# Value products of a decoder layer's attention in groups of eight heads in place of four, with full-width turns

## The chip, the cores and the metric

The kernel runs on one core of one Trainium2 chip. The metric is device time in microseconds of one execution, the median over the runs. A core has TensorE (matrix products and transposes, results in PSUM banks of 128x512 float32), VectorE, ScalarE, GpSimd, and SyncE, from which DMAs are issued. They work beside each other and meet by semaphores.

## What is computed

A decoder layer over x of 32 batches x 256 tokens x 256 features, in float32: multi-query attention (16 heads of 16, one shared key and value head), then a recurrent, gated cross mixer, then a feed-forward product with int8 weights.

```
h = layernorm(x)
q = (h @ wq + bq) as 16 heads of 16;  k = h @ wk + bk;  v = h @ wv + bv      # k, v: one head
x = x + softmax(q k^T / sqrt(256)) v  (all heads) @ wo + bo
h = layernorm(x);  r_t = decay * r_(t-1) + ctx_t * ctx_t;  inp = (h * r) @ Wi.T + bi
gate = sigmoid(inp @ Wg.T + bg);  state = tanh((gate*state + (1-gate)*inp) @ A.T + inp @ Bm.T)
x = x + state @ Wo.T + bo2
h = layernorm(x);  x = x + quantised(h) @ weight_int8.T * scales + bias
```

The change touches only the attention line. It does the same arithmetic in another grouping.

## The kernel before, in words

The program has three phases: slots (attention and all that the recurrence needs ahead of time), until about 922 us; the 256 steps of the recurrence, until about 1240 us; the feed-forward part. The change lies in the slots, and in three constants around them.

**Slots.** A slot is one turn of `body(s)` on every engine. Seven stages run in it at once on seven different batches: `LN, QKV, MAXES, MAXROW, SCORES, TAIL, GATE`, each one slot behind the other, so that batch b is in QKV in slot b+1 and in TAIL in slot b+5. There are 38 slots with work. Within a slot the order on each engine is written out by hand as 16 steps. Each step has, on TensorE, one product of scores for the exponentials (L531, batch in SCORES, 512 columns into `sbank`) and one pair for the maxima (L543, batch in MAXES, into `mbank`); on ScalarE an exponential of 128x512 into `prob`; on VectorE a maximum over 128x512 (L955) into `mx`. Both banks are doubled, so TensorE may be at most two steps ahead of ScalarE (`probs_ready`) and of VectorE (`max_taken`).

Between the steps stands everything else, at fixed places on TensorE: the turn (transposes) of xhat in step 0 (L489), the product for q in step 2, the turn of the maxima in step 2 (L562), the turn of xn in step 3, keys and values in step 4 (L573), the turn of attn in step 5, Wi in step 6 (L497), wo in step 7 (L596), the turn of V in step 8 (L602), Wg in step 10, the turn of ctx in step 11, Bm and A in steps 12 and 14 (L629). The turns of xhat, maxima, xn, attn, V and ctx share one bank, `tbank`, in the order `T_ORDER`; each waits until the one before it was read out. After the turn of xn that reader is VectorE's `gated` (L969, step 4), which multiplies the turned xn with r.

**Value products.** The softmax is not divided before the product with V: `vst` holds V beside a column of ones, so that a product gives both the weighted values and the sum. A head needs 32 columns of the array (16 values, the ones), so four heads lie side by side, as four column tiles of 32, and the 16 heads are done in four groups `k4`. For each group: `weigh` (L510) makes eight products (two key halves, four heads) into `pvbank`, when its four exponentials are there; `pv_copy` on ScalarE copies 128x256 to `pvs` one step later; `turn_heads` (L518) turns it back in two transposes into `hbank`, two steps after `weigh`; VectorE takes the reciprocals of the sums (`heads_sums`, L892) and multiplies (`heads_scaled`, L901), two operations of 128x64, into `attn`. `pvbank` and `hbank` are the halves of one bank, and `H_ORDER` makes every step of the cycle wait for the one before. Groups 0, 1, 2 are weighed in steps 5, 9, 13 of their batch's SCORES slot, group 3 in step 1 of the next slot (TAIL). `attn` is complete after group 3, and is turned in step 5.

**Keys.** k is split into bfloat16 parts by VectorE in six steps `k_step` (slot steps 6 to 11). They end in two tiles: `ka` (96 rows, for the maxima) and `kb`, a copy of `ka` with a 97th row of ones (for the scores, where that row meets the negated maximum).

**xhat.** VectorE normalises the next batch in step 14 (L920, two halves; by then L955, the two scans L1006 of step 13 and L955 again have run), and TensorE turns it in step 0 of the next slot. GpSimd adds bias rows to `xres` (L327, two operations, after xn is ready in step 12, and L307, two more, for the next slot).

Of the kernel before, what the change touches and what calls it, by code (L numbers as in the profile page):

```python
# [14 lines left out]
P = 128  # L15
# [27 lines left out]
H_ORDER = [("pv", TAIL, 4, 3), ("heads", TAIL, 4, 3), ("pv", SCORES, 4, 0), ("heads", SCORES, 4, 0),  # L43
           ("pv", SCORES, 4, 1), ("heads", SCORES, 4, 1), ("pv", SCORES, 4, 2), ("heads", SCORES, 4, 2)]
# [70 lines left out]
def bass_decoder_layer(nc, x, ctx_in, wq, bq, wk, bk, wv, bv, wo, bo, Wi, bi, Wg, bg, A, Bm, Wo, bo2, decay,  # L115
                       w8, wscale, bias, row_masks, out):
    with ExitStack() as st:
# [43 lines left out]
        prob = pool[:, 8192:12288].rearrange("p (r k h q) -> p r k h q", r=2, k=KD, h=4)  # L161
# [10 lines left out]
        ka = sb("ka", [P, RING, S], BF16)  # L172
# [4 lines left out]
        pvs = sb("pvs", [P, S])  # L177
        rsum = sb("rsum", [P, KD, 4])
# [32 lines left out]
        mbank, sbank, pvbank, tbank = bank[0:2], bank[2:4], bank[4][:, 0:S], bank[5]  # L211
        hbank = bank[4][:, S:2 * S]
# [32 lines left out]
        def bank_reader(order, s, i):  # L245
# [7 lines left out]
            return V("const_set"), 3  # L253
# [22 lines left out]
        def wait_alone(eng, *waits):  # L276


            waits = [(at, value if isinstance(value, int) else eng.compute_val(value)) for at, value in waits]
            eng.wait_ge(V("const_set"), 3)  # L280
            for at, value in waits:
                wait(eng, at, value)

        @block.gpsimd
        def _(pl):
# [11 lines left out]
            pl.wait_ge(V("const_set"), 3)  # L297
# [170 lines left out]
        def _(pe):  # L468
            pe.wait_ge(V("const_set"), 3)
# [31 lines left out]
            def weigh(s, stage, k4, i):  # L501

                r = s.ring(stage)
                pe.wait_ge(V("probs_ready"), s.count(stage, STEPS, 4 * k4 + 4))
                if k4 == 0:
# [8 lines left out]
            def turn_heads(s, stage, k4, i):  # L514
                pe.wait_ge(V("pv_copied"), s.count(stage, 4, k4 + 1))
                bank_free(pe, H_ORDER, s, i)
                for m in range(KD):
                    ins = pe.transpose(hbank[:, m * P:(m + 1) * P], pvs[:, m * P:(m + 1) * P], ident[:, :])  # L518
                ins.then_inc(V("t_heads"), 1)

            def body(s):
                for step in range(STEPS):
                    if s.active(SCORES):

                        r, k4, kt, pair = s.ring(SCORES), step // 4, step % 4 // 2, step % 2
                        if step == 0:
                            pe.wait_ge(max_loaded[r], s.ring_count(SCORES, 32))
                            pe.wait_ge(V("k_steps"), s.count(SCORES, 6, 6))
                        wait(pe, V("probs_ready"), s.count(SCORES, STEPS, step - 1))
                        h = 4 * k4 + 2 * pair  # L530
# [3 lines left out]
                    if s.active(MAXES):  # L534

                        r = s.ring(MAXES)
                        if step == 0:
                            pe.wait_ge(q_loaded[r], s.ring_count(MAXES, 96))
                            pe.wait_ge(V("k_steps"), s.count(MAXES, 6, 5))
                        wait(pe, V("max_taken"), s.count(MAXES, STEPS, step - 1))  # L540
                        m, h = step // 8, 2 * (step % 8)
                        for e in range(2):
                            ins = pe.matmul(mbank[step % 2][:, e * S:(e + 1) * S], qx[0:MROW, r, h + e, m * P:(m + 1) * P],  # L543
                                            ka[0:MROW, r, :], start=True, stop=True)
# [5 lines left out]
                    if step == 1 and s.active(TAIL):  # L550
                        weigh(s, TAIL, 3, 0)
                    if step == 2:
# [6 lines left out]
                        if s.active(MAXROW):  # L559
                            pe.wait_ge(V("max_taken"), s.count(MAXROW, STEPS, STEPS))  # L560
                            bank_free(pe, T_ORDER, s, 1)
                            pe.transpose(tbank[0:32, 0:P], mx[:, s.ring(MAXROW, 2), :], ident[:, :]).then_inc(V("t_max"), 1)  # L562
                    if step == 3:
                        if s.active(TAIL):
                            turn_heads(s, TAIL, 3, 1)
# [10 lines left out]
                    if step == 5:  # L576
                        if s.active(SCORES):
                            weigh(s, SCORES, 0, 2)
                        if s.active(TAIL):
                            pe.wait_ge(V("heads_ready"), s.count(TAIL, 4, 4))  # L580
                            bank_free(pe, T_ORDER, s, 3)
                            turn4(attn, V("t_attn"))
# [566 lines left out]
```

## Time and profile before

| | |
|---|---|
| median of 3 runs | 1358.52 us (1358.23 to 1359.02) |
| the profiled execution | 1359.26 us, its span 1357.4 us |
| 0 to 180 us, slots filling up | granted TensorE clock 0.86 of full |
| 180 to 808 us, steady slots | clock 1.00; TensorE busy 625.56 of 628 us, VectorE 504.20, ScalarE 376.40, GpSimd 198.13 |
| 808 to 922 us, slots emptying | clock 1.00; TensorE 106.12 of 114 us, VectorE 64.50 |
| 922 to 1240 us, recurrence | clock 0.95; TensorE 261.34 of 318 us |

A matrix product's record lasts from its start until its result is there, so records overlap, and busy TensorE is not TensorE at its peak: what an operation costs TensorE is read from its start to the start of the next. A float32 product of 128x256 leaves two records. A row of the timeline may merge several records of one kind ("x8"); its time then runs from the first start to the last end.

### The profile page before, as it was taken

The numbers are of one execution on the slowest core, as the hardware profiler recorded it, in microseconds if no ns is written. First come the engines' busy times: TensorE is split into PE (matmuls) and PEld (weight loads), VectorE is DVE, ScalarE is ACT, GpSimd is POOL, SyncE is SP. The second block draws the span as 40 slices with busy tenths as digits, with TensorE's granted clock in tenths as the row PEclk, the third lists the DMA queues.
The fourth block names the chain that finished last, engine by engine and source line by source line (L and its number), as shares of the span: only waits on it lengthen the run. The fifth ranks groups of instructions, "written<-read, shape, count | busy, mean of one in ns | idle before, by whom it ended". The sixth has DMA issues, their size and how long they took to land.

```text
span 1357.4 us, 32897 instructions
## 1 busy us (share of the span) xinstructions
PE 1188.8 (88%) x12281; PEld 865.6 (64%) x12281; DVE 984.8 (73%) x3371; ACT 617.0 (45%) x1481; POOL 338.7 (25%) x491
## 2 busy tenths in 40 slices
PE   3668999999999999999999999987888888888653
PEld 2335666776777666676667766665666766767542
DVE  2756788788778778878877877545888887888543
ACT  1235555655655655565565565642222222222441
POOL 1112233323224233332322422220111111111600
PEclk7888999999999999999999999997999999999897
DMA  6453455355445446545444543101111211111122
GB/s 125 69 91 68 87 98 113 75 105 97 98 96 96 106 87 98 113 76 103 95 100 95 95 101 67 64 32 44 57 54 51 57 52 53 56 50 48 53 102 98
DMA packets 151236, 109.55 MB, mean 81 GB/s; under 512 B 13862, under 2 KB 146982, under 8 KB 151078
## 3 DMA queue, kind: packets, MB, share of 16 engines
q1 hardware_dynamic: 149088, 107.33, 37.0%
q8 instruction: 99, 1.62, 0.5%
q14 instruction: 59, 0.48, 0.1%
q10 hardware_dynamic: 1990, 0.12, 0.1%
HBM read 69.39 MB, written 37.75 MB: 79 GB/s over the span
## 4 chain that ended last, share of the span: by engine, by line
PE 72%; DVE 11%; DMA 8%; ACT 4%; issue 3%; SPq 0%; POOL 0%; ACTq 0%; DVEq 0%; POOLq 0%
PE bank L497 13%; PE bank L681 10%; PE bank L510 9%; PE bank L531 9%; PE bank L629 8%; PE bank L543 8%; DMA out_dram<-xres 5%; PE bank L489 5%; DVE uh L1072 4%; PE bank L596 4%; ACT xres L737 3%; PE bank L518 2%; PE bank L573 2%; DVE ln L1048 2%; DMA pool<-q_parts 1%
## 5 line engine op out<-in xcount | busy, mean ns | idle before, releaser
L955 DVE TENSOR_REDUCE mx<-bank 128x2 f32<-128x512 f32 x512 | 345.5, 681 | 186.9 <-PE bank L543 183.1
L737 ACT ACTIVATE pool<-bank 128x512 f32<-128x512 f32 x512 | 305.6, 599 | 314.1 <-PE bank L531 308.7
L543 PE MATMUL bank<-ka,pool 96*128 96x256 bf16 x1024 | 200.1, 277 | 36.9 <-DMA pool<-q_parts 25.5
L531 PE MATMUL bank<-pool,kb 97*128 97x512 bf16 x512 | 197.0, 387 | 0.3 <-ACT pool L737 0.3
L543 PEld LDWEIGHTS bank<-ka,pool 96*128 96x128 bf16 x1024 | 99.3, 100 | 128.1 <-DMA pool<-q_parts 27.0
L737 ACT ACTIVATE xres<-bank 128x64 f32<-128x64 f32 x256 | 57.1, 223 | 255.3 <-PE bank L681 255.3
L681 PE MATMUL bank<-uh,Apart 128*128 128x32 f16 x3072 | 120.3, 179 | 53.9 <-DVE uh L1072 49.1
L681 PEld LDWEIGHTS bank<-uh,Apart 128*128 128x128 bf16 x3072 | 95.1, 97 | 101.6 <-DVE uh L1072 101.1
L510 PE MATMUL bank<-pool,vst 128*32 128x256 f32 x2048 | 138.8, 388 | 5.2 <-DVE attn L901 1.9
L650 PE MATMUL bank<-WoT,xres 128*128 128x128 f32 x512 | 118.9, 319 | 0.0
L312 POOL TENSOR_TENSOR qres<-qf,qpart 128x512 f32<-128x512 f32 x32 | 37.1, 1159 | 281.7 <-ACT qpart L737 281.7
L1072 DVE TENSOR_TENSOR uh<-attn,xres 128x64 f16<-128x64 f32 x256 | 57.8, 226 | 63.5 <-ACT xres L737 63.4
L681 PE MATMUL bank<-ul,Apart 128*128 128x32 f16 x2048 | 94.7, 179 | 0.0
L510 PEld LDWEIGHTS bank<-pool,vst 128*32 128x32 f32 x2048 | 56.3, 109 | 56.1 <-issue 23.6
L337 POOL TENSOR_SCALAR ln<-ln 128x1 f32<-128x1 f32 x64 | 15.3, 239 | 291.0 <-DVE ln L1050 291.0
L320 POOL TENSOR_SCALAR ln<-ln 128x2 f32<-128x2 f32 x64 | 14.1, 220 | 278.9 <-DVE ln L914 278.9
L531 PEld LDWEIGHTS bank<-pool,kb 97*128 97x128 bf16 x512 | 50.0, 98 | 51.1 <-issue 37.4
L650 PEld LDWEIGHTS bank<-WoT,xres 128*128 128x128 f32 x512 | 81.2, 201 | 0.0
L1077 DVE TENSOR_TENSOR ul<-u,uh 128x32 f16<-128x32 f32 x512 | 75.4, 189 | 0.0
L1074 DVE TENSOR_TENSOR u<-attn,xres 128x32 f32<-128x32 f32 x512 | 73.5, 185 | 0.0
L327 POOL TENSOR_TENSOR xres<-xres,bo_row 128x256 f32<-128x256 f32 x64 | 70.6, 1124 | 10.2 <-DVE xn L920 9.2
L681 PEld LDWEIGHTS bank<-ul,Apart 128*128 128x128 bf16 x2048 | 69.3, 97 | 0.0
(128 smaller groups left out, 2219.4 us busy)
## 6 DMA issues: line engine op xcount, KB each, us to landing
pool<-q_parts SPq DMA_DIRECT2D x192, 128.0 KB, 5.0
q_parts<-qpart SPq DMA_DIRECT2D x32, 384.0 KB, 2.7
xin<-in_x_dram SPq DMA_DIRECT2D x32, 256.0 KB, 3.0
xres<-in_x_dram SPq DMA_DIRECT2D x32, 256.0 KB, 3.1
cin<-in_ctx_dram SPq DMA_DIRECT2D x32, 256.0 KB, 3.7
x_rows<-xres SPq DMA_DIRECT2D x32, 256.0 KB, 2.1
drive_rows<-drive SPq DMA_DIRECT2D x32, 256.0 KB, 2.2
cin<-drive_rows SPq DMA_DIRECT2D x64, 128.0 KB, 3.7
```

The source lines that it names most:

```text
L497: ins = pe.matmul(dst[:, m * S:(m + 1) * S], w[:, k, m * P:(m + 1) * P], act[:, k, :], start=(k == 0), stop=(k == KD - 1))
L510: ins = pe.matmul(pvbank[32 * j:32 * (j + 1), :], vst[:, r, kt, :], prob[:, k4 % 2, kt, j, :], start=(kt == 0), stop=(kt == KD - 1), skip_ ...
L531: pe.matmul(sbank[step % 2][:, :], kb[0:MROW + 1, r, kt * P:(kt + 1) * P], qx[0:MROW + 1, r, h:h + 2, :], start=True, stop=True).then_inc( ...
L543: ins = pe.matmul(mbank[step % 2][:, e * S:(e + 1) * S], qx[0:MROW, r, h + e, m * P:(m + 1) * P], ka[0:MROW, r, :], start=True, stop=True)
L629: ins = pe.matmul(dbank[1][:, m * D:(m + 1) * D], act[:, k, m * P:(m + 1) * P], w[:, k, :], start=(act is inp and m == 0 and k == 0), stop ...
L650: ins = pe.matmul(sbank[c % 2][:, half * P:(half + 1) * P], state[:, c % 4 // 2, k, c % 2 * P:(c % 2 + 1) * P], WoT[:, k, half * P:(half + ...
L681: ins = pe.matmul(acc[:, m], Apart[:, w, k, m * P:(m + 1) * P], rhs[:, q % 2, k, :], start=False, stop=(rhs is ul and k == KD - 1 and w == ...
L737: act.activation(dst, src, func, **kw).then_inc(V(signal), 1)
L955: dve.tensor_reduce(mx[:, s.ring(MAXES, 2), H * m + h:H * m + h + 2], mbank[step % 2][:, :].rearrange("p (e q) -> p e q", e=2), AX_X, ALU. ...
L1072: dve.tensor_tensor(uh[:, j], g, last, ALU.mult).then_inc(V("u_high"), 1)
L1074: dve.tensor_tensor(u[:, j, k], g[:, k], last[:, k], ALU.mult).then_inc(V("u_full"), 1)
L1077: dve.tensor_tensor(ul[:, j, k], u[:, j, k], uh[:, j, k], ALU.subtract).then_inc(V("u_low"), 1)
```

## The change

- Groups of eight heads in place of four: `H_ORDER` has two entries of each kind; `weigh` makes 16 products into the whole bank, at steps 9 (heads 0 to 7, SCORES) and 1 (heads 8 to 15, TAIL); steps 5 and 13 lose theirs. `pv_copy` copies 128x512, in steps 10 and 2. `turn_heads` has four transposes, in steps 11 and 3; steps 7 and 15 lose theirs. VectorE's reciprocal covers 16 sums, its two products 128x128 each, in steps 11 and 3. `prob` is twice as large.
- The step order of the scores runs over eight heads of one key half and then of the other.
- V is turned as 128 rows (the whole of `kf`) in place of its own 16, and the maxima as 128 rows of `mx` in place of 32 (the rest is set to zero once, at the start).
- One key tile: the row of ones is added in the first `k_step`, `kb` serves both products, `ka` and the sixth `k_step` go.

```diff
-H_ORDER = [("pv", TAIL, 4, 3), ("heads", TAIL, 4, 3), ("pv", SCORES, 4, 0), ("heads", SCORES, 4, 0),
-           ("pv", SCORES, 4, 1), ("heads", SCORES, 4, 1), ("pv", SCORES, 4, 2), ("heads", SCORES, 4, 2)]
+H_ORDER = [("pv", TAIL, 2, 1), ("heads", TAIL, 2, 1), ("pv", SCORES, 2, 0), ("heads", SCORES, 2, 0)]
...
-        mx = sb("mx", [P, 2, 32])
+        mx = sb("mx", [P, 2, P])
...
+            pl.memset(mx[:, :, :], 0.0).then_inc(V("const_set"), 1)
...
-                for kt in range(KD):
-                    for j in range(4):
-                        ins = pe.matmul(pvbank[32 * j:32 * (j + 1), :], vst[:, r, kt, :], prob[:, k4 % 2, kt, j, :],
-                                        start=(kt == 0), stop=(kt == KD - 1), skip_group_check=True)
+                for e in range(2):
+                    for kt in range(KD):
+                        for j in range(4):
+                            ins = pe.matmul(hbank[32 * j:32 * (j + 1), e * S:(e + 1) * S], vst[:, r, kt, :],
+                                            prob[:, g, kt, 4 * e + j, :], start=(kt == 0), stop=(kt == KD - 1),
+                                            skip_group_check=True)
...
-                for m in range(KD):
-                    ins = pe.transpose(hbank[:, m * P:(m + 1) * P], pvs[:, m * P:(m + 1) * P], ident[:, :])
+                for n in range(2 * KD):
+                    ins = pe.transpose(hbank[:, n * P:(n + 1) * P], pvs[:, n * P:(n + 1) * P], ident[:, :])
...
-                        r, k4, kt, pair = s.ring(SCORES), step // 4, step % 4 // 2, step % 2
+                        r, g, kt, pair = s.ring(SCORES), step // 8, step % 8 // 4, step % 4
...
-                            ins = pe.transpose(tbank[:, m * HD:(m + 1) * HD], kf[MROW:MROW + HD, 0, m * P:(m + 1) * P],
-                                               ident[MROW:MROW + HD, MROW:MROW + HD])
+                            ins = pe.transpose(tbank[:, m * P:(m + 1) * P], kf[:, 0, m * P:(m + 1) * P], ident[:, :])
...
-                copy(pvs[:, :], pvbank, "pv_copied")
+                copy(pvs[:, :], hbank[:, :], "pv_copied")
...
-                    dve.tensor_scalar(kf[:, 1, :], kf[:, 0, :], masks[:, 0:1], None, ALU.mult).then_inc(V("k_steps"), 1)
+                    dve.tensor_scalar(kf[:, 1, :], kf[:, 0, :], masks[:, 0:1], masks[:, 3:4], ALU.mult, ALU.add)\
+                       .then_inc(V("k_steps"), 1)
...
-                if n == 5:
-                    wait(dve, V("scores_ready"), s.count(QKV, STEPS, -3 * STEPS))
-                    ins = dve.tensor_scalar(kb[:, r, :], ka[:, r, :], masks[:, 3:4], None, ALU.add)
...
-                    stage, k4 = {3: (TAIL, 3), 7: (SCORES, 0), 11: (SCORES, 1), 15: (SCORES, 2)}.get(step, (None, None))
-                    heads = k4 is not None and s.active(stage)
+                    stage, g = {3: (TAIL, 1), 11: (SCORES, 0)}.get(step, (None, None))
+                    heads = g is not None and s.active(stage)
```

How the work stands on the engines in a steady slot, at the three places where it matters. TensorE, steps 4 and 5, before: keys and values (L573), the scores (L531) and the pair for the maxima (L543) of step 5, the product of group 0, the turn of attn.

```order
L573 MATMUL bank<-xhatT,wkv_sb 128x256 [waits drive_ready]
L573 MATMUL bank<-xhatT,wkv_sb 128x256
L531 MATMUL bank<-pool,kb 128x512 [waits probs_ready]
L543 MATMUL bank<-ka,pool 128x256 [waits max_taken]
L543 MATMUL bank<-ka,pool 128x256
L510 MATMUL bank<-pool,vst 32x256 [waits heads_ready,v_ready,probs_ready]
L510 MATMUL bank<-pool,vst 32x256 x7
L489 MATMUL bank<-ident,attn 128x128 [waits gated,heads_ready]
L489 MATMUL bank<-ident,attn 128x128 x3
```

The same place now:

```order
L573 MATMUL bank<-xhatT,wkv_sb 128x256 [waits drive_ready]
L573 MATMUL bank<-xhatT,wkv_sb 128x256
L531 MATMUL bank<-pool,kb 128x512 [waits probs_ready]
L543 MATMUL bank<-kb,pool 128x256 [waits max_taken]
L543 MATMUL bank<-kb,pool 128x256
L487 MATMUL bank<-ident,attn 128x128 [waits gated,heads_ready]
L487 MATMUL bank<-ident,attn 128x128 x3
```

The product has left; the turn of attn, with its two waits, stands directly behind the scores of step 5. TensorE, steps 12 to 14, before: Bm, the scores of step 13, the product of group 2, the scores of step 14, A.

```order
L629 MATMUL bank<-BmT,inp 128x256 x3
L531 MATMUL bank<-pool,kb 128x512 [waits probs_ready]
L543 MATMUL bank<-ka,pool 128x256 [waits max_taken]
L543 MATMUL bank<-ka,pool 128x256
L510 MATMUL bank<-pool,vst 32x256 [waits heads_ready,probs_ready]
L510 MATMUL bank<-pool,vst 32x256 x7
L531 MATMUL bank<-pool,kb 128x512 [waits probs_ready]
L543 MATMUL bank<-ka,pool 128x256 [waits max_taken]
L543 MATMUL bank<-ka,pool 128x256
L629 MATMUL bank<-AT,mix 128x256 [waits mixed]
```

The same place now:

```order
L620 MATMUL bank<-BmT,inp 128x256 x3
L531 MATMUL bank<-pool,kb 128x512 [waits probs_ready]
L543 MATMUL bank<-kb,pool 128x256 [waits max_taken]
L543 MATMUL bank<-kb,pool 128x256
L531 MATMUL bank<-pool,kb 128x512 [waits probs_ready]
L543 MATMUL bank<-kb,pool 128x256 [waits max_taken]
L543 MATMUL bank<-kb,pool 128x256
L620 MATMUL bank<-AT,mix 128x256 [waits mixed]
```

Two steps of scores now follow each other with nothing between them. VectorE, steps 13 to 0, before: maximum, scans, maximum, xhat, maximum, heads of group 2, gate.

```order
L955 TENSOR_REDUCE mx<-bank 128x2 [waits max_scores]
L1006 SCALAR_TENSOR_TENSOR rT<-decay_c,csq 128x256 [waits d_inp,csq_ready]
L1006 SCALAR_TENSOR_TENSOR rT<-decay_c,csq 128x256
L955 TENSOR_REDUCE mx<-bank 128x2 [waits max_scores]
L920 TENSOR_SCALAR xhat<-xin,ln 128x256 [waits ln1_rstd,t_xhat]
L920 TENSOR_SCALAR xhat<-xin,ln 128x256
L955 TENSOR_REDUCE mx<-bank 128x2 [waits max_scores]
L892 RECIPROCAL rsum<-bank 128x8 [waits t_heads]
L901 TENSOR_TENSOR attn<-bank,rsum 128x64 [waits sums_inv]
L901 TENSOR_TENSOR attn<-bank,rsum 128x64
L1013 TENSOR_SCALAR gate<-th 128x512
```

The same place now:

```order
L939 TENSOR_REDUCE mx<-bank 128x2 [waits max_scores]
L990 SCALAR_TENSOR_TENSOR rT<-decay_c,csq 128x256 [waits d_inp,csq_ready]
L990 SCALAR_TENSOR_TENSOR rT<-decay_c,csq 128x256
L939 TENSOR_REDUCE mx<-bank 128x2 [waits max_scores]
L905 TENSOR_SCALAR xhat<-xin,ln 128x256 [waits ln1_rstd,t_xhat]
L905 TENSOR_SCALAR xhat<-xin,ln 128x256
L939 TENSOR_REDUCE mx<-bank 128x2 [waits max_scores]
L997 TENSOR_SCALAR gate<-th 128x512
```

Up to xhat the queue is the same; the heads behind the maximum of step 15 are gone.

## Rows read from the trace of the kernel before

**Rows 1.** The page: busy time, share of the span and instructions of the engines
```profile
PE 1188.8 (88%) x12281; PEld 865.6 (64%) x12281; DVE 984.8 (73%) x3371; ACT 617.0 (45%) x1481; POOL 338.7 (25%) x491
```
**Rows 2.** Groups by form, then one line's durations (min/median/max, first and last start), 180 to 820 us
```profile
L901 DVE TENSOR_TENSOR attn<-bank,rsum 128x64 f32<-128x64 f32 x196 | 34.6, 218 | 1.7
...
L920 DVE TENSOR_SCALAR xn<-xres,ln 128x256 f32<-128x256 f32 x48 | 17.5, 407 | 0.0
...
L489 PE MATMUL bank<-ident,xhat x100: 272/273/332, 180.3 to 808.0; 128*128 128x128 f32 x100
```
**Rows 3.** Timeline of TensorE (start, us, ...), first half of a slot
```profile
415.52 0.66 PE L489 MATMUL bank<-ident,xhat 128*128 128x128 f32 x4
...
416.24 0.38 PE L543 MATMUL bank<-ka,pool 96*128 96x256 bf16 x2
416.72 1.07 PE L510 MATMUL bank<-pool,vst 128*32 128x256 f32 x16
417.72 0.39 PE L531 MATMUL bank<-pool,kb 97*128 97x512 bf16 x1
...
419.90 0.27 PE L562 MATMUL bank<-ident,mx 128*32 128x128 f32 x1
420.01 0.38 PE L531 MATMUL bank<-pool,kb 97*128 97x512 bf16 x1
...
421.32 0.38 PE L543 MATMUL bank<-ka,pool 96*128 96x256 bf16 x2
...
423.94 0.66 PE L489 MATMUL bank<-ident,attn 128*128 128x128 f32 x4
```
**Rows 4.** Timeline of TensorE, second half of the slot before it
```profile
403.08 0.38 PE L543 MATMUL bank<-ka,pool 96*128 96x256 bf16 x2
403.39 0.29 PE L602 MATMUL bank<-ident,kf 16*128 16x16 f32 x2
403.62 0.39 PE L531 MATMUL bank<-pool,kb 97*128 97x512 bf16 x1
...
408.65 0.38 PE L543 MATMUL bank<-ka,pool 96*128 96x256 bf16 x2
408.87 1.89 PE L629 MATMUL bank<-BmT,inp 128*128 128x256 f32 x8
...
410.82 0.38 PE L543 MATMUL bank<-ka,pool 96*128 96x256 bf16 x2
411.13 1.07 PE L510 MATMUL bank<-pool,vst 128*32 128x256 f32 x16
```
**Rows 5.** Timeline of VectorE, the same two halves
```profile
409.61 0.66 DVE L955 TENSOR_REDUCE mx<-bank 128x2 f32<-128x512 f32 x1
...
411.43 0.69 DVE L955 TENSOR_REDUCE mx<-bank 128x2 f32<-128x512 f32 x1
412.03 1.76 DVE L1006 TENSOR_TENSOR_SCAN rT<-decay_c,csq 128x256 f32<-128x256 f32 x2
...
414.29 1.18 DVE L920 TENSOR_SCALAR xhat<-xin,ln 128x256 f32<-128x256 f32 x2
...
421.76 0.68 DVE L955 TENSOR_REDUCE mx<-bank 128x2 f32<-128x512 f32 x1
422.36 0.68 DVE L969 TENSOR_TENSOR rT<-bank,rT 128x512 f32<-128x512 f32 x1
```
**Rows 6.** Timeline of GpSimd: the first slot that has this addition, and a steady one
```profile
91.10 1.41 POOL L307 TENSOR_TENSOR xres<-xres,bo_row 128x256 f32<-128x256 f32 x2
...
411.00 2.24 POOL L327 TENSOR_TENSOR xres<-xres,bo_row 128x256 f32<-128x256 f32 x2
413.20 1.79 POOL L307 TENSOR_TENSOR xres<-xres,bo_row 128x256 f32<-128x256 f32 x2
```
**Rows 7.** Timeline of TensorE, last slot with value products
```profile
898.30 1.07 PE L510 MATMUL bank<-pool,vst 128*32 128x256 f32 x16 [0.78 <-DVE attn L901]
...
901.75 0.63 PE L489 MATMUL bank<-ident,attn 128*128 128x128 f32 x4 [0.94 <-DVE rT L969]
```

More of the change, by code:

```diff
@@ L575, in body @@
                         ins.then_inc(V("d_kv"), 1)
[L576 to L582, printed above, removed]
+                    if step == 5 and s.active(TAIL):
+                        pe.wait_ge(V("heads_ready"), s.count(TAIL, 2, 2))
+                        bank_free(pe, T_ORDER, s, 3)
+                        turn4(attn, V("t_attn"))
                     if step == 6 and s.active(GATE):
@@ L586, in body @@
                         dense(dbank[1], WiT, rT, V("d_inp"))
-                    if step == 7:
-                        if s.active(SCORES):
-                            turn_heads(s, SCORES, 0, 3)
-                        if s.active(TAIL):
-                            pe.wait_ge(V("attnT_ready"), s.count(TAIL, 1, 1))
-                            bank_free(pe, D0_ORDER, s, 1)
-                            for m in range(KD):
-                                for k in range(KD):
-                                    ins = pe.matmul(dbank[0][:, m * D:(m + 1) * D], attnT[:, k, m * P:(m + 1) * P],
-                                                    wo_sb[:, k, :], start=(k == 0), stop=(k == KD - 1))
-                            ins.then_inc(V("d_wo"), 1)
+                    if step == 7 and s.active(TAIL):
+                        pe.wait_ge(V("attnT_ready"), s.count(TAIL, 1, 1))
+                        bank_free(pe, D0_ORDER, s, 1)
+                        for m in range(KD):
+                            for k in range(KD):
+                                ins = pe.matmul(dbank[0][:, m * D:(m + 1) * D], attnT[:, k, m * P:(m + 1) * P],
+                                                wo_sb[:, k, :], start=(k == 0), stop=(k == KD - 1))
+                        ins.then_inc(V("d_wo"), 1)
                     if step == 8 and s.active(QKV):
@@ L617, in body @@
                             turn4(cin[:, s.ring(TAIL, 2)], V("t_ctx"))
-                    if step == 13 and s.active(SCORES):
-                        weigh(s, SCORES, 2, 6)
                     if step in (12, 14) and s.active(GATE):
@@ L633, in body @@
                             ins.then_inc(V("d_drive"), 1)
-                    if step == 15 and s.active(SCORES):
-                        turn_heads(s, SCORES, 2, 7)
             slots(pe, body, turn_weights)
@@ L758, in turned_weights, with pv_copy @@
                 act.wait_ge(V("bg_halved"), 1)
[L760 to L763 removed]
+            def pv_copy(s, stage, g):
+                act.wait_ge(V("pv_ready"), s.count(stage, 2, g + 1))
+                wait(act, V("t_heads"), s.count(stage, 2, g))
+                copy(pvs[:, :], hbank[:, :], "pv_copied")
             def body(s):
@@ L767, in body @@
                     if s.active(SCORES):
-                        k4, kt, pair = step // 4, step % 4 // 2, step % 2
+                        g, kt, pair = step // 8, step % 8 // 4, step % 4
                         act.wait_ge(V("scores_ready"), s.count(SCORES, STEPS, step + 1))
-                        if step % 4 == 0:
-                            wait(act, V("pv_ready"), s.count(SCORES, 4, k4 - 1))
-                        copy(prob[:, k4 % 2, kt, 2 * pair:2 * pair + 2, :],
+                        if step % 8 == 0:
+                            wait(act, V("pv_ready"), s.count(SCORES, 2, g - 1))
+                        copy(prob[:, g, kt, 2 * pair:2 * pair + 2, :],
                              sbank[step % 2][:, :].rearrange("p (h q) -> p h q", h=2), "probs_ready", ACT.Exp,
@@ L832, in body @@
                         copy(csq[:, :, :].rearrange("p k q -> p (k q)"), tbank[:, :], "csq_ready", ACT.Square)
-                    if step == 14 and s.active(SCORES):
-                        pv_copy(s, SCORES, 2)
                     if step == 15 and s.active(GATE):
```

109 lines of the change are left out of this document (52 added, 57 removed).

## The prediction

> **What bounds the kernel now.** I read the page's busy shares first: TensorE 88%, VectorE 73%, so neither is full over the whole program [rows 1]. The change touches only the slots (32 of them per stage), so I looked for their length. The transposes of xhat open every slot and never miss one: 100 records, four a slot, between 180.3 and 808.0 us, which is 25 slots or 24 steps of 26.14 us [rows 2]. The 26 steady slots are therefore half of the time, and the question is what closes this loop of 26.14 us.
>
> The timeline of TensorE for one slot shows it working end to end, except at three kinds of place. First, the products with `vst` (L510) cost more than their streaming. The pair of L543 ahead of one starts at 410.82 and the product at 411.13, 0.31 us later, where the same pair ahead of a dense product takes 0.22 (408.65 to 408.87) [rows 4]; so 0.09 is lost on entering. Inside, 416.72 to 417.72 is 1.00 us for 16 records that run four abreast [rows 3]; four abreast stream 256 columns in about 0.216 (the eight records of L629 start at 408.87 and are through 0.22 ahead of the pair at 410.82, after 1.73: 0.216 each), four such groups are 0.864, and about 0.14 goes on filling and leaving. A product of four heads costs 1.09 in all, 0.23 of it fixed. Second, the transposes of V, 16 rows high: 403.08 to 403.39 to 403.62 is 0.09 of entering and 0.23 for two [rows 4]. Third, two waits on VectorE: xhat, at the head of the slot, and the wait for the heads of the last group ahead of the product in step 1, where the entering gap is 0.26 in place of 0.09 (the L543 pair before it, from 416.24, streams for 0.22, the product starts at 416.72) [rows 3].
>
> The timeline of VectorE says who closes the loop. In the second half of the slot it is busy without a pause: the maximum of step 12 at 409.61, that of step 13 at 411.43, two scans from 412.03, the maximum of step 14, and the two halves of xhat from 414.29 to 415.47 [rows 5]. TensorE starts turning xhat at 415.52 [rows 3], 0.05 later. So the loop is: TensorE from the turn of xhat to the scores of step 13, then VectorE's maximum 13, scans, maximum 14, xhat, and back. At step 13 the two engines are close to a tie: the L543 pair ends at 410.82 + 0.38 = 411.20, could be read at 411.24, and is read at 411.43. The slack is 0.19 us.
>
> **The change, leg by leg of that loop** (times are those of the slot of before; shifts are against it).
>
> *Turn of xhat to the turn of attn.* The wait for heads before the product of step 1 goes, as the heads of the first group are done at step 11: -0.17. The product holds eight heads: four more groups of 0.216, +0.86. The turn in step 3 has four transposes in place of two; one costs 0.11 (the maxima's single one, 419.90 to 420.01 [rows 3]): +0.22. So step 4's pair starts at 421.32 + 0.91 = 422.23 and is read from 422.65. The product of step 5, which began 1.00 ahead of the turn of attn, at 422.94, is gone, so TensorE wants to turn attn at 422.85 + 0.91 = 423.76. But that turn must also wait until the turned xn has left its bank (`gated`, L969). VectorE does that after the maximum of step 4: 0.60 (421.76 to 422.36) and then 0.68 [rows 5], so 422.65 + 0.60 + 0.69 = 423.94, and TensorE starts at 423.99. Before it started at 423.94. **The whole saving of the product at step 5 (1.09) is eaten**: 0.91 by the bigger steps ahead of it, 0.23 by a new wait on `gated`. Shift +0.05. The heads operations lie just inside this: transposes ready at 421.79, reciprocal 0.2, two products; they now take 128 elements each in place of 64. Twice the elements costs between nothing more and twice 0.218 [rows 2]; by the reduction of 512 elements in 0.69 [rows 5] against 64 in 0.218 an element is 1 ns, so I take +0.07 each, and VectorE is free at 422.58, 0.07 before it is needed.
>
> *Turn of attn to the scores of step 13.* The turn in step 7 goes, -0.22. The transposes of V take 128 rows in place of 16, two at 0.11 in place of 0.31: -0.09. The product in step 9 has eight heads, +0.86; the turn in step 11 four transposes, +0.22. Sum +0.77, with the 0.05 above +0.82. The product that goes at step 13 (another 1.09) and the turn of step 15 (0.22) lie behind this point, where VectorE decides; they buy nothing. The pair of step 13 is ready at 411.24 + 0.82 = 412.06 in place of 411.43, after the slack is used: +0.63.
>
> *Maximum 13 to xhat.* Here VectorE and GpSimd take turns. GpSimd's addition of 128x256 takes 0.70 each where VectorE does nothing of the kind (two in 1.41 at 91.10), but 2.24 for two from 411.00 and 1.79 from 413.20 [rows 6]; the scans take 1.76 for two, and the two halves of xhat 1.18 [rows 5], where xn, the same operation, takes 0.41 each [rows 2], overlapping by 0.09. Each waits for the other to finish an operation: the second scan and the first half of xhat lose about 0.47 and 0.45. By the Trainium skill, SBUF — State Buffer, section "SBUF: two separate sides", VectorE and GpSimd share one port pair under an exclusive lock and the loser is blocked for the whole instruction; the trace agrees, with 1.18 for two where two free ones would take 0.73. GpSimd starts when xn is ready, after the maximum of step 12. That one's scores come at 408.65 + 0.38 + 0.04 + 0.82 = 409.89, against 409.61 now: +0.28 only, as VectorE's queue gave it 0.54 of slack (it loses the copy of the key tile, 0.15, and gains 0.13 in the heads). So GpSimd runs 0.35 earlier against the scans: its second addition starts at 412.34 and holds the ports until about 413.04, when the first scan, from 412.66, has waited 0.35. The second scan waits as now, the maximum of step 14 ends 0.9 later than now (xhat would begin at 415.19), but GpSimd's fourth addition is then over and the first half of xhat no longer waits, -0.45. xhat is ready at +0.45 in place of +0.63.
>
> The loop is **26.14 + 0.45 = 26.6 us**. TensorE's own work falls by about 0.7 a slot and its idle time rises by more. 26 slots: +11.7. In the first three slots with scores VectorE is not full and some of the products' 0.23 shows: -1, an estimate. In the last four, TensorE has little to hide the chain behind: from the product at 898.30 to the turn of attn at 901.75 it waits again and again, the last time 0.94 for the very L969 that I expect in every slot [rows 7], and it grows by 0.86, by up to 0.2 for the copy of 512 columns, by 0.22 and 0.14, 1.4 in all. Taken whole once and in part in the three slots before: +2.5, bounds +1 and +5. A further memset at the start lies beside the loads: nothing; without that cover it is below 0.5. Sum +13.2. The profiled execution took 1359.26 for its span of 1357.4; the median of the runs is 0.74 lower, 1358.52, so **1371.8 us**.
>
> **Rivals.**
> *TensorE is the bound and keeps what it saves.* Then a slot loses 2 x 0.23, the wait of 0.17, 0.09 for V and 0.06 where a turn directly behind a product starts slowly: 0.78, or 26 x 0.78 = 20, **1338 us**. For it: TensorE has hardly a gap in the steady slot. Against: the slack of 0.19 at step 13 and the start on xhat 0.05 behind VectorE. It wins only if VectorE's leg from the maximum of step 12 shortens by over 1 us. Chance 0.06.
>
> *The ports give back more than they take.* Both losses, 0.47 and 0.45, could vanish and no new one come: then a slot is 26.14 + 0.63 - 0.92 = 25.85, 26 x -0.29 + 1.5 = -6, **1352 us**. It decides once the alternation returns more than 0.63 instead of my 0.18. Against: GpSimd still has four additions between xn and xhat and VectorE has three operations of this kind there. Chance 0.07, and 0.05 that it comes out level, within 0.2%.
>
> *Every narrow tile costs a drain.* The maxima are turned through 32 columns; if that cost what the product's entering and leaving cost, about 0.19, widening it to 128 would save it on the loop: +0.26 a slot, 6.8 + 1.5, **1367 us**. Against: it starts at 419.90 and the next at 420.01, 0.11 with no gap. The Trainium skill, TensorEngine Tiling (Array Packing), section "Key Properties", says that changing the tiling mode drains the engine; the rows of V and of the products agree (0.09 ahead of each), this row does not. Chance 0.10.
>
> *The heads or the ports cost more.* If the two heads operations double (0.22 each more), `gated` and the maximum of step 12 are later by 0.3 each and a slot is about 0.9 longer: **1383 us**. Chance 0.10.
>
> **How the numbers follow.** The forecast with a per-slot loss of 0.25 to 0.7 us, 1366 to 1378, has 0.62. Slower by over 0.2% (2.7 us, about what can be told from no change): 0.62 + 0.10 + 0.10 = 0.82. Same 0.05, faster 0.13. The range must leave out at most 0.2: it takes the forecast, the drain rival and the lower half of the last, 1361 to 1380.
>
> **What would show it.** In the profile after: transposes of xhat 26.5 to 26.7 apart; a product of eight heads 1.87 from its start to the next matmul; idle time of TensorE ahead of the turn of attn, released by L953 (`gated`), near 0.2 a slot; TensorE waiting 0.6 or more at step 0 for a maximum and for xhat; V's transposes without a gap; VectorE with idle time ahead of the maxima of steps 11 to 13. Slots below 26.14 would make it wrong, and so would a turn of attn that starts behind the scores of step 5 at once.

## The result and the profile after

The changed kernel takes 1378.01 us (median of 4 runs, 1377.01 to 1379.17) against 1358.38 us beside it (1356.67 to 1359.02): a ratio of 1.0139, 95% interval 1.0126 to 1.0152. It is **slower by 19.6 us**, where 13.3 were forecast; the time lies 2 us inside the upper end of the stated range, 1361 to 1380.

The page of the profile after, busy shares and then the chain that ended last by engine. TensorE's share of the chain was 72% before and VectorE's 11%:

```profile
PE 1177.0 (86%) x12281; PEld 873.3 (63%) x12281; DVE 975.8 (71%) x3147; ACT 616.8 (45%) x1417; POOL 338.2 (25%) x492
PE 59%; DVE 21%; DMA 9%; issue 5%; ACT 4%; SPq 1%; POOL 0%; ACTq 0%; DVEq 0%; POOLq 0%
```

TensorE is busy for 11.8 us less than in [rows 1] and the program is longer: it waits more. The slot's length, from one line's durations (min/median/max, then first and last start, 180 to 800 us):

```profile
L487 PE MATMUL bank<-ident,xhat x96: 272/273/332, 179.9 to 795.7; 128*128 128x128 f32 x96
```

96 records are 24 turns of four; the last record starts about 0.4 behind the first of its turn, so a slot is (795.7 - 179.9 - 0.4)/23 = **26.76 us**, against 26.14 in [rows 2] (26.13 by the starts themselves). Every slot length below is read in this way. The profiled spans are 1357.4 and 1375.7 us, 18.3 apart: -1.0 until the seventh slot, 25 steps x 0.62 = +15.5 in the steady slots, +3.2 from there to the last product with A, +0.6 in all that follows.

The timeline of TensorE after, one slot (start, us, engine, line, operation; in brackets idle time and releaser). It answers to [rows 3, 4]:

```profile
393.99 0.66 PE L487 MATMUL bank<-ident,xhat 128*128 128x128 f32 x4 [0.18 <-DVE xhat L905]
...
400.70 0.38 PE L543 MATMUL bank<-kb,pool 96*128 96x256 bf16 x2
...
402.00 0.38 PE L543 MATMUL bank<-kb,pool 96*128 96x256 bf16 x2
402.56 0.63 PE L487 MATMUL bank<-ident,attn 128*128 128x128 f32 x4 [0.17 <-DVE rT L953]
...
407.80 0.38 PE L596 MATMUL bank<-ident,kf 128*128 128x128 f32 x2
408.02 0.38 PE L531 MATMUL bank<-pool,kb 97*128 97x512 bf16 x1
...
408.55 1.93 PE L509 MATMUL bank<-pool,vst 128*32 128x256 f32 x32
410.41 0.39 PE L531 MATMUL bank<-pool,kb 97*128 97x512 bf16 x1
...
416.29 0.38 PE L543 MATMUL bank<-kb,pool 96*128 96x256 bf16 x2
...
420.19 0.38 PE L543 MATMUL bank<-kb,pool 96*128 96x256 bf16 x2 [0.70 <-DVE mx L939]
420.75 0.66 PE L487 MATMUL bank<-ident,xhat 128*128 128x128 f32 x4 [0.18 <-DVE xhat L905]
```

Three waits on VectorE are to be seen that TensorE did not have, or had shorter: on `gated` ahead of the turn of attn, on the maximum of step 14 and on xhat at the head of the slot. The product of eight heads takes 1.86 (1.87 forecast), V's two transposes 0.22.

The timeline of VectorE, the same slot, and that of GpSimd; they answer to [rows 5, 6]:

```profile
401.12 0.69 DVE L939 TENSOR_REDUCE mx<-bank 128x2 f32<-128x512 f32 x1
401.73 0.68 DVE L953 TENSOR_TENSOR rT<-bank,rT 128x512 f32<-128x512 f32 x1
...
413.23 0.69 DVE L939 TENSOR_REDUCE mx<-bank 128x2 f32<-128x512 f32 x1 [0.29 <-PE bank L543]
...
414.67 0.66 DVE L939 TENSOR_REDUCE mx<-bank 128x2 f32<-128x512 f32 x1
...
416.71 0.69 DVE L939 TENSOR_REDUCE mx<-bank 128x2 f32<-128x512 f32 x1
417.32 2.15 DVE L990 TENSOR_TENSOR_SCAN rT<-decay_c,csq 128x256 f32<-128x256 f32 x2
...
419.97 0.72 DVE L905 TENSOR_SCALAR xhat<-xin,ln 128x256 f32<-128x256 f32 x2
```

```profile
416.06 1.79 POOL L325 TENSOR_TENSOR xres<-xres,bo_row 128x256 f32<-128x256 f32 x2
417.82 2.17 POOL L305 TENSOR_TENSOR xres<-xres,bo_row 128x256 f32<-128x256 f32 x2
```

The two scans take 2.15 for 1.76, and xhat 0.72 for 1.18: the port wait has moved from xhat to the first scan, which takes 1.08 alone for 0.69. The first scan by itself, before and after:

```profile
412.03 0.69 DVE L1006 TENSOR_TENSOR_SCAN rT<-decay_c,csq 128x256 f32<-128x256 f32 x1
```

```profile
417.32 1.08 DVE L990 TENSOR_TENSOR_SCAN rT<-decay_c,csq 128x256 f32<-128x256 f32 x1
```

The last slot with value products, timeline of TensorE:

```profile
914.54 1.93 PE L509 MATMUL bank<-pool,vst 128*32 128x256 f32 x32 [0.69 <-ACT pool L725]
...
919.48 0.63 PE L487 MATMUL bank<-ident,attn 128*128 128x128 f32 x4 [1.12 <-DVE rT L953]
```

4.94 us from product to turn, for 3.45 in [rows 7]: +1.49, with +1.4 forecast.

### The profile page after: what moved, and what is told of

It is laid out like the page before. It is cut to its first block, busy times and chain, and to the rows that moved or that the text cites. A ratio compares the mean times of both kernels' runs of the same rounds, so it can differ in the third digit from the quotient of the medians.

```text
span 1375.7 us, 32326 instructions
## 1 busy us (share of the span) xinstructions
PE 1177.0 (86%) x12281; PEld 873.3 (63%) x12281; DVE 975.8 (71%) x3147; ACT 616.8 (45%) x1417; POOL 338.2 (25%) x492
## 4 chain that ended last, share of the span: by engine, by line
PE 59%; DVE 21%; DMA 9%; issue 5%; ACT 4%; SPq 1%; POOL 0%; ACTq 0%; DVEq 0%; POOLq 0%
PE bank L495 12%; PE bank L669 10%; PE bank L509 9%; PE bank L531 6%; PE bank L543 6%; DMA out_dram<-xres 5%; PE bank L620 5%; DVE rT L990 4%; DVE uh L1056 4%; PE bank L487 4%; PE bank L590 4%; DVE mx L939 3%; ACT xres L725 3%; DMA pool<-q_parts 2%; DVE ln L1032 2%
## 5 line engine op out<-in xcount | busy, mean ns | idle before, releaser
L725 ACT ACTIVATE pool<-bank 128x512 f32<-128x512 f32 x512 | 302.3, 599 | 339.3 <-PE bank L531 337.4
L543 PE MATMUL bank<-kb,pool 96*128 96x256 bf16 x1024 | 200.3, 278 | 57.0 <-DMA pool<-q_parts 27.9
L531 PE MATMUL bank<-pool,kb 97*128 97x512 bf16 x512 | 195.5, 384 | 1.4 <-ACT pool L725 1.4
L543 PEld LDWEIGHTS bank<-kb,pool 96*128 96x128 bf16 x1024 | 97.0, 99 | 156.4 <-DMA pool<-q_parts 31.0
L509 PE MATMUL bank<-pool,vst 128*32 128x256 f32 x2048 | 126.9, 389 | 0.7 <-ACT pool L725 0.7
L509 PEld LDWEIGHTS bank<-pool,vst 128*32 128x32 f32 x2048 | 60.9, 111 | 50.0 <-issue 10.6
L335 POOL TENSOR_SCALAR ln<-ln 128x1 f32<-128x1 f32 x64 | 15.5, 242 | 291.5 <-DVE ln L1034 291.5
L531 PEld LDWEIGHTS bank<-pool,kb 97*128 97x128 bf16 x512 | 49.9, 98 | 38.4 <-issue 26.4
```

Source lines behind the costliest of these rows:

```text
L509: ins = pe.matmul(hbank[32 * j:32 * (j + 1), e * S:(e + 1) * S], vst[:, r, kt, :], prob[:, g, kt, 4 * e + j, :], start=(kt == 0), stop=(kt ...
L531: pe.matmul(sbank[step % 2][:, :], kb[0:MROW + 1, r, kt * P:(kt + 1) * P], qx[0:MROW + 1, r, h:h + 2, :], start=True, stop=True).then_inc( ...
L725: act.activation(dst, src, func, **kw).then_inc(V(signal), 1)
```

## The experiments

The theory: the slot is a loop through TensorE up to the scores of step 13, and then through VectorE's maximum, scans and xhat; the change lengthens the first leg, and what it removes lies on the other side. The rival: what counts is TensorE's own work, with its narrow tiles. A run's whole time carries some us of chance from the first slots (the seventh slot starts between 147 and 154 us in these profiles), so the slot length is the finer measure; it repeats to 0.01. Each ratio below is to the kernel before as it ran beside that experiment (medians of 1358.8 to 1360.1 us).

**e1, the first product moved behind the loop's turning point.** On the changed kernel (its copy, turn and scaling follow it to steps 14 and 15):

```diff
-                    if step == 9 and s.active(SCORES):
-                        weigh(s, SCORES, 0, 2)
...
-                        if s.active(SCORES):
-                            turn_heads(s, SCORES, 0, 3)
...
+                    if step == 13 and s.active(SCORES):
+                        weigh(s, SCORES, 0, 2)
+                    if step == 15 and s.active(SCORES):
+                        turn_heads(s, SCORES, 0, 3)
```

> The changed kernel with its first group weighed in step 13 in place of 9, copied in step 14, turned and scaled in step 15. Work is the same, only its place moves behind the scores of step 13. Theory (the loop runs over TensorE up to step 13 and then over VectorE): the loop loses 0.86 + 0.22 us ahead of step 13 and also the 0.23 of that product's own entering and leaving, so the slot of 26.76 us shortens until another wait closes it. The next is the product with Wg in step 10, which needs VectorE's residual sum of step 8 and now comes about 1.9 us sooner: I expect a slot of 26.1 to 26.4 us and 1361 to 1370 us. Rival (what counts is TensorE's own work and its narrow tiles): 26.7 to 26.8 us a slot and 1378 us, as no instruction is added or removed.

1369.14 us, ratio to the kernel before 1.0077 (1.0061 to 1.0094). One line's durations, and from the timeline of TensorE:

```profile
L487 PE MATMUL bank<-ident,xhat x92: 270/272/273, 200.1 to 783.9; 128*128 128x128 f32 x92
```

```profile
401.55 1.97 PE L495 MATMUL bank<-inp,WgT 128*128 128x256 f32 x8 [0.69 <-DVE xres L961]
```

26.52 us a slot, 0.24 less than after the change with the same instructions: the place costs, not the work. The slot lies above the expected 26.1 to 26.4, since the next wait, on the residual sum, takes 0.69.

**e2, the turn of attn one step later.** On the changed kernel, `if step == 5 and s.active(TAIL)` becomes `step == 6`, ahead of the product with Wi.

> The changed kernel with the turn of attn placed behind the scores of step 6 in place of step 5. Theory (that turn waits about 0.15 us more than it should for the turned xn to be read out, on the loop): the scores of step 6, 0.44 us of work, fill the wait; the product with Wi behind it needs the same semaphore, which is then there. Slot 26.76 - 0.1 to 0.25, time 1372 to 1376 us. Rival (the wait only stands in for one that would come a step later, at the scores for the maxima or at xhat): 26.76 us a slot, 1378 us.

1374.77 us, ratio 1.0114 (1.0097 to 1.0131).

```profile
L487 PE MATMUL bank<-ident,xhat x92: 272/273/329, 204.7 to 792.1; 128*128 128x128 f32 x92
```

26.68 us: 0.07 comes back, less than expected. The wait on `gated` is on the loop, but most of it returns a step later. In this run's timeline the turn starts at 400.15 and, 0.44 of streaming later, the product with Wi could start; it does at 400.80 and then takes 1.80 for 1.73, 0.28 lost. It waits for `gated`, which ended at 399.89, and for ScalarE's copy of keys and values out of the bank that it writes, which ended at 400.65:

```profile
399.21 0.68 DVE L953 TENSOR_TENSOR rT<-bank,rT 128x512 f32<-128x512 f32 x1
400.18 0.47 ACT L725 ACTIVATE kf<-bank,kv_bias 128x256 f32<-128x256 f32 x1
400.80 1.96 PE L495 MATMUL bank<-rT,WiT 128*128 128x256 f32 x8
```

So the copy came last, by 0.76, and took the place of the wait on `gated`; the expectation had named only `gated`.

**e3, the wide turns alone.** The kernel before, with V and the maxima turned as 128 rows:

```diff
-                            pe.transpose(tbank[0:32, 0:P], mx[:, s.ring(MAXROW, 2), :], ident[:, :]).then_inc(V("t_max"), 1)
+                            pe.transpose(tbank[:, 0:P], mx[:, s.ring(MAXROW, 2), :], ident[:, :]).then_inc(V("t_max"), 1)
...
-                            ins = pe.transpose(tbank[:, m * HD:(m + 1) * HD], kf[MROW:MROW + HD, 0, m * P:(m + 1) * P],
-                                               ident[MROW:MROW + HD, MROW:MROW + HD])
+                            ins = pe.transpose(tbank[:, m * P:(m + 1) * P], kf[:, 0, m * P:(m + 1) * P], ident[:, :])
```

> The kernel before, with one part of the change alone: V and the maxima turned as 128 rows. Theory: V's two transposes cost 0.22 us in place of 0.31 and the maxima's one 0.11 as now, but in the kernel before the second half of the slot is VectorE's, whose queue runs without a pause from the maximum of step 8, which stands ahead of the turn of V; so nothing comes of it: slot 26.13 us, 1357 to 1359 us. Rival (narrow tiles drain the engine wherever they stand): 0.1 to 0.3 us a slot less, 1348 to 1356 us.

1358.78 us, ratio 0.9996 (0.9983 to 1.0009).

```profile
L490 PE MATMUL bank<-ident,xhat x92: 272/273/329, 202.6 to 777.9; 128*128 128x128 f32 x92
```

26.13 us: nothing, as expected. As VectorE closes the loop here, this run can't tell what the wide turns are worth to TensorE; e12 does.

**e4, the one key tile alone**, on the kernel before: the row of ones is added in the first `k_step`, `ka` and the sixth step go, as in the change.

> The kernel before, with one part of the change alone: one key tile. It takes 0.15 us off VectorE's queue in step 11. Theory: VectorE closes the loop from there on, with a slack of 0.19 us of TensorE at step 13, so 0.1 to 0.15 us of it show, unless the turn-taking with GpSimd takes them back: slot 26.0 to 26.1, 1354 to 1358 us. Rival (TensorE is the bound): 26.13 us and 1358 us.

1356.03 us, ratio 0.9977 (0.9967 to 0.9986).

```profile
L488 PE MATMUL bank<-ident,xhat x92: 272/273/332, 203.1 to 777.7; 128*128 128x128 f32 x92
```

26.10 us: of the 0.15 only 0.03 shows. The timelines of VectorE in step 11 say why, first of the kernel before, then of e4:

```profile
408.34 0.68 DVE L955 TENSOR_REDUCE mx<-bank 128x2 f32<-128x512 f32 x1
408.93 0.20 DVE L892 RECIPROCAL rsum<-bank 128x8 f32<-128x8 f32 x1
409.04 0.24 DVE L944 TENSOR_SCALAR kb<-ka,masks 128x256 bf16<-128x256 bf16 x1
409.19 0.35 DVE L901 TENSOR_TENSOR attn<-bank,rsum 128x64 f32<-128x64 f32 x2
```

```profile
404.77 0.67 DVE L953 TENSOR_REDUCE mx<-bank 128x2 f32<-128x512 f32 x1
405.36 0.20 DVE L891 RECIPROCAL rsum<-bank 128x8 f32<-128x8 f32 x1
405.59 0.36 DVE L900 TENSOR_TENSOR attn<-bank,rsum 128x64 f32<-128x64 f32 x2
...
406.02 0.66 DVE L953 TENSOR_REDUCE mx<-bank 128x2 f32<-128x512 f32 x1
```

The products wait for the reciprocals, 0.23 from start to start; the copy stood in that wait, and with it the distance was 0.26. From the maximum of step 11 to that of step 12 it is 1.25 us in e4 and 1.27 before.

**e5 and e6, without GpSimd's additions.** The kernel before and the changed one, each with

```diff
-                    for k in range(KD):
-                        ins = pl.tensor_tensor(xres[:, i, k, :], xres[:, i, k, :], bo_row[:, :], ALU.add)
+                    ins = pl.tensor_tensor(xres[:, i, 0, 0:2], xres[:, i, 0, 0:2], bo_row[:, 0:2], ALU.add)
```

and the same for the second bias row; these rows are left out of the result.

> The kernel before, with GpSimd's four additions of bias rows a slot (128x256 each) cut down to two columns of one half, so that the bias rows are left out of the result. Theory (VectorE closes the loop because the second scan and the first half of xhat each lose about 0.45 us to these additions): VectorE's leg loses 0.9 us and is off the loop; TensorE's own work is the bound, 25.6 to 25.8 us a slot. Rival (the additions are hidden, TensorE is the bound already): 26.13 us.

> The changed kernel with the same additions cut down, bias rows left out of the result. Theory: the changed kernel's loss comes from meeting VectorE's leg later; without the 0.9 us of port waits it loses that meeting by little: 25.7 to 25.9 us a slot, so 0.0 to 0.2 more than the kernel before without them, where it is 0.62 more with them. Rival (the larger product and the waits of the change cost TensorE 0.6 us a slot whatever VectorE does): 0.6 us more than the kernel before without them.

One execution each: 1347.69 and 1355.08 us. One line's durations, e5 and then e6, and VectorE's timeline in e6:

```profile
L487 PE MATMUL bank<-ident,xhat x96: 271/272/275, 202.8 to 796.4; 128*128 128x128 f32 x96
```

```profile
L485 PE MATMUL bank<-ident,xhat x96: 272/273/333, 203.1 to 798.6; 128*128 128x128 f32 x96
```

```profile
407.54 1.26 DVE L988 TENSOR_TENSOR_SCAN rT<-decay_c,csq 128x256 f32<-128x256 f32 x2
...
409.31 0.72 DVE L903 TENSOR_SCALAR xhat<-xin,ln 128x256 f32<-128x256 f32 x2
```

25.79 and 25.87: **the change costs 0.08 us a slot without the additions and 0.62 with them.** The rival, that its waits cost 0.6 whatever VectorE does, falls. Free scans take 1.26 for two and free halves of xhat 0.72. The two times lie further apart than the slots make them (25 x 0.08 = 2): 3 us more in the slots that empty, and 2 in the recurrence, whose granted clock was 0.95 in e5 and 0.92 in e6, over 315 and 317 us.

**e7 and e8, the next waits of e1 taken away.** e7 is e1 with the residual sum ahead of the key step in VectorE's step 8; e8 is e7 with `gated` ahead of the maximum of step 4:

```diff
+                    if step == 4 and s.active(GATE):
+                        dve.wait_ge(V("t_xn2"), s.count(GATE, 1, 1))
...
                     if s.active(MAXES):
                         m, h = step // 8, 2 * (step % 8)
```

> The changed kernel with its first group weighed in step 13 as in e1, and VectorE's residual sum of step 8 put ahead of its key step. Theory: the product with Wg waited 0.69 us a slot for that sum, 0.39 of it for the key step ahead of it; a slot of 26.52 us becomes 26.0 to 26.2, the time 1355 to 1362 us. Rival (the wait moves to xhat in full): 26.5 us, 1369 us.

> As e7, and VectorE's product on the turned xn (gated) put ahead of the maximum of step 4. It takes the 0.17 us wait and the slow start off the turn of attn. Theory: another 0.1 to 0.2 us a slot, 25.8 to 26.0 us, 1348 to 1357 us, below the kernel before; TensorE is then near its own sum of 25.15 us plus what it waits at xhat. Rival (VectorE's leg now decides alone): no gain over e7.

e7 took 1359.21 us, ratio 1.0005 (0.9996 to 1.0015); e8 took 1357.36, ratio 0.9986 (0.9975 to 0.9996).

```profile
L487 PE MATMUL bank<-ident,xhat x92: 270/272/273, 199.4 to 774.4; 128*128 128x128 f32 x92
```

```profile
L487 PE MATMUL bank<-ident,xhat x96: 270/272/273, 199.5 to 798.9; 128*128 128x128 f32 x96
```

26.12 and 26.05 us: with its order mended the change is level with the kernel before (e8 is ahead by 0.1%). e8 gained 0.08 over e7, where 0.1 to 0.2 was expected, and stays above the 25.8 to 26.0 us expected of its slot.

**e9 and e10, the additions moved.** The kernel before and the changed one, with GpSimd's two additions of the first bias row (`bias_added`) taken from the head of its slot and put between its first and second subtraction for q. Nothing is left out.

> The kernel before with GpSimd's two additions of the first bias row (L307) placed behind its first subtraction for q, about 6 us into the slot, in place of the slot's start; nothing else. Theory (the ports, not VectorE's work, make it close the loop): the first half of xhat no longer waits 0.45 us for them, and the second scan's wait stays, so the slot falls from 26.13 to TensorE's own sum plus little, 25.7 to 25.9 us, the time to 1347 to 1354 us. Rival (the port wait moves to another operation on VectorE's leg): 26.0 to 26.13 us, 1355 to 1358 us.

> The changed kernel with the same additions moved. In it the additions hold up both scans (2.15 us for two against 1.26 free) and not xhat. With two of the four gone from there, theory: 0.4 to 0.5 us come back, a slot of 26.76 becomes 26.2 to 26.4, the time 1365 to 1370 us; it stays 0.4 to 0.6 behind the kernel before with the same edit. Rival (without the port waits the change costs nothing): level with the kernel before with the same edit.

e9 took 1348.51 us, ratio 0.9920 (0.9904 to 0.9936); e10 took 1367.31, ratio 1.0057 (1.0042 to 1.0072). One line's durations and VectorE's timeline of e9, then the same of e10:

```profile
L491 PE MATMUL bank<-ident,xhat x96: 271/272/276, 203.2 to 796.8; 128*128 128x128 f32 x96
```

```profile
406.20 1.75 DVE L1008 TENSOR_TENSOR_SCAN rT<-decay_c,csq 128x256 f32<-128x256 f32 x2
...
408.46 0.72 DVE L922 TENSOR_SCALAR xhat<-xin,ln 128x256 f32<-128x256 f32 x2
```

```profile
L489 PE MATMUL bank<-ident,xhat x92: 272/273/332, 205.5 to 783.8; 128*128 128x128 f32 x92
```

```profile
412.71 1.66 DVE L992 TENSOR_TENSOR_SCAN rT<-decay_c,csq 128x256 f32<-128x256 f32 x2
...
414.88 0.72 DVE L907 TENSOR_SCALAR xhat<-xin,ln 128x256 f32<-128x256 f32 x2
```

25.79 and 26.27 us. One move of two operations is worth 0.34 us a slot to the kernel before, all that leaving out the four gave, and makes TensorE its bound: in e9 xhat is ready at 409.18, and TensorE, which has no gap ahead of it, turns it only at 409.58. The change stays 0.48 behind.

**e11 and e12, the best of both groupings.** e11 is e8 with the additions moved and the residual sum ahead of the maximum of step 8; e12 is e9 with the edits of e3 and e4, in groups of four heads.

> All edits together on the changed kernel: first group weighed in step 13; the product on the turned xn ahead of the maximum of step 4; the residual sum ahead of the maximum of step 8; GpSimd's first additions moved as in e9. Theory: no wait of over 0.1 us is left on TensorE but the one at step 9's maximum, and a slot comes near TensorE's own sum of 25.15 us: 25.4 to 25.7 us, time 1338 to 1348 us, faster than both kernels. Rival (the ports or VectorE's queue, full through the second half, decide): 25.9 to 26.1 us, 1353 to 1358 us.

> The kernel before with GpSimd's additions moved as in e9, and the two parts of the change tried alone in e3 and e4: V and the maxima turned as 128 rows, and one key tile. Groups of four heads. In e3 the wider turns bought nothing because VectorE closed the loop. With the additions moved TensorE closes it, so theory: V's 0.09 us shows now, a slot of 25.79 becomes 25.70, the time 2 to 3 us below that of e9, 1344 to 1348 us. Rival (the wide turns save nothing at all): 25.79 us. The one key tile lies on VectorE and should add nothing.

e11 took 1346.77 us, ratio 0.9905 (0.9888 to 0.9921); e12 took **1344.42 us, ratio 0.9898 (0.9881 to 0.9914)**. e11 and e12:

```profile
L489 PE MATMUL bank<-ident,xhat x96: 270/272/274, 200.8 to 791.6; 128*128 128x128 f32 x96
```

```profile
L491 PE MATMUL bank<-ident,xhat x96: 271/272/273, 199.0 to 790.1; 128*128 128x128 f32 x96
```

25.67 and 25.69 us. In e12 V's wide turn pays its 0.1 us a slot (from the pair ahead of it to the scores behind it 0.44 us, for 0.54 in e9), which it did not in e3: the same edit, worth nothing while VectorE closed the loop. The maxima's turn takes 0.11 in both. The groups of eight, 0.5 us less work for TensorE, end level with the groups of four even in a new order, as they leave waits (0.28 at the product with Wi, behind ScalarE's copy as in e2, and 0.22 at the maximum of step 8), and lose in the slots that empty: 120.4 us from the last turn of xhat to the last product with A in e11, 114.0 in e12.

## Why the prediction held, and where it was off

The direction, the loop and its turning point held. Leg by leg, in us a slot, from the starts in [rows 3 to 5] and in the timelines above (the turn of xhat before at 389.39, the same row a slot earlier):

| leg | before | after | shift | forecast |
|---|---|---|---|---|
| turn of xhat to turn of attn | 8.42 | 8.57 | +0.15 | +0.05 |
| turn of attn to the pair of step 13 | 13.01 | 13.73 | +0.72 | +0.77 |
| that pair to its maximum | 0.61 | 0.42 | -0.19 | -0.19 |
| that maximum to the next turn of xhat | 4.09 | 4.04 | -0.05 | -0.18 |
| sum | 26.13 | 26.76 | +0.63 | +0.45 |

By the mean of 23 slots the shift is 0.62.

- **The saving of the product at step 5 was eaten as worked out.** The pair of step 4 starts 6.71 behind the turn of xhat, 5.80 before: +0.91. The turn of attn waits for `gated`, which ends at 402.41; it starts 0.15 behind that, where I took 0.05. That is the 0.10 of the first leg.
- **The mis-sized term is the port wait that I let come back: the last leg gave back 0.05, not 0.18.** I gave VectorE's step 11 -0.15 for the key tile and +0.13 for the larger heads. From the maximum of step 11 to that of step 12 it is 1.44 us after the change, 1.25 in e4 and 1.27 before: the key tile gives 0.02 and the heads cost 0.19. So the maximum of step 12, and with it xn and GpSimd's additions, came 0.46 later, not 0.28, and GpSimd ran ahead of the scans by 0.23 more than before, not by 0.35. GpSimd's second addition therefore ended 0.53 behind the start of the first scan, where I had 0.38, and the scan waited longer. The first half of xhat lost its wait (-0.46, -0.45 forecast), but from the scans' start to xhat's start it is 0.39 more in place of 0.27; with 0.02 of small shifts that is -0.05 in all, and not -0.18.
- **My own figures for that scan do not agree.** I named a wait of 0.35 for it and then let xhat begin 0.9 later; with 0.63 for the late start, 0.35 would have made it 0.98, and the slot 26.67 us. The sum counts 0.27. In every steady slot a scan that waits ends 0.55 behind the end of the addition that it meets, so the addition's end that I had, 0.38 behind the scan's start, would have made a scan of 0.93, a wait of 0.24; the sum was near that, and the 0.35 was not.
- **One sign failed.** I named idle time of VectorE ahead of the maxima of steps 11 to 13. It is there at step 11 (0.29 in the row above), and the maximum of step 13 starts 0.42 behind its pair, as soon as it can; at step 12 there is none, as VectorE's own queue decides there.
- The fringes: +3.2 at the end for +2.5. The -1.0 at the start equals the forecast, but shows nothing: in the profiles of e3 and e4, which hardly change the first slots, the seventh slot starts 3.8 and 3.3 us sooner than in that of the kernel before. That it fits is luck. The rest, about 2 us of the 19.6, lies in the later phases (0.6) and in the scatter of the medians (1.3 between spans and medians); its cause stays open.
- **Rivals.** That TensorE is the bound and keeps its saving falls with e1 and with e5 beside e6. A drain for the maxima's narrow tile falls too: its turn takes 0.11 us at 128 columns as at 32, and what e12 gains over e9 is V's 0.10. The heads did not double: 286 ns for 128 elements against 218 for 64, as taken. The port waits gave back 0.05, not 0.63.

With the additions moved, the turn of xhat in e9 and then in e10:

```profile
409.58 0.60 PE L491 MATMUL bank<-ident,xhat 128*128 128x128 f32 x4
```

```profile
415.65 0.66 PE L489 MATMUL bank<-ident,xhat 128*128 128x128 f32 x4 [0.17 <-DVE xhat L907]
```

The same four legs of e10 stand +0.38, +0.73, -0.19 and -0.44 us against those of e9, 0.48 in all. In e9 VectorE has 0.34 to spare at xhat; in e10 TensorE turns xhat 0.05 behind its end, so VectorE closes the loop again. The change's longer first legs use up that slack and more, and the scans still wait 0.4 for the additions that are left.

## What to carry to other kernels

Before an edit saves work on the busiest engine, find the instruction at which the loop passes to another engine, and ask on which side of it the saving falls: here about 0.6 us a slot of TensorE's work went (25.79 in e9, where it never waits, against 25.67 less 0.50 of waits in e11), nearly all of it where VectorE decided or a semaphore held, and what was added stood ahead of it. Coarser groups free an engine of fixed costs, but shift work in time, and the shift is paid at every hand-over. And a queue that shows no idle time may still be waiting inside its instructions: compare the duration of one operation at two places (0.41 against a mean of 0.62) before taking it as work.

## What the runs showed of the hardware

- VectorE and GpSimd hold each other up: scans (1.26 free for two, 1.75 with one wait, 2.15 with two), float32 normalisation from SBUF (0.72 free for two, 1.18 with one wait), and GpSimd's additions (1.41 for two free, 1.79 to 2.24). They do so by whole operations: in every steady slot of the kernel before, the changed one, e9 and e10, a scan that waited ended 0.55 us behind the end of the addition that it met, with durations between 1.08 and 1.17. Not expected was how much the order decides: moving two of four additions gave the kernel all that leaving out four gave, 0.34 us a slot, because the remaining wait then fitted into slack.
- A product in column tiles of 32 costs about 0.09 us to enter and 0.14 to fill and leave, once for 8 products (1.00 us) or for 16 (1.86); a single transpose of 32 columns showed neither. What tells these apart was not tried.
- After the change the turn of xhat started 0.05 to 0.06 us after the record that released it had ended, the turn of attn 0.15 after `gated`, in every slot; the product with Wi of e2 started 0.15 after ScalarE's copy. Each waits on two semaphores; why they differ was not tried.
